# Layer 1's group statistics measured on each evicted pack instead of on the tile that comes back from HBM

## The chip, the cores and the metric

The kernel runs on the eight cores of one Trainium2 chip, two images per core, with no exchange between cores. Its time is that of the slowest core, in microseconds on the device. The engines are TensorE (PE), VectorE (DVE), ScalarE (ACT), GpSimd (POOL) and SyncE (SP, which issues most DMAs; ScalarE issues the others). Each executes its instructions in order and waits for the others on semaphores.

## The reference

```python
def _gn(v, G=32, eps=1e-5):            # 32 groups of 16 channels
    g = v.reshape(B_, G, C_ // G, H_, W_)
    return ((g - mean(g)) / sqrt(var(g) + eps)).reshape(v.shape)
# layer 0: keys = softmax over the 4096 pixels of K_w (49 x 512) applied to _gn(x);
#   filters (512 x 7 x 7) = _gn(x) times keys; conv0_w, layer norm, ReLU, conv1_w;
#   depthwise 7 x 7 convolution of _gn(x) with them, one filter per image and channel
x = x + _L0_conv_ref(_gn(x), ...)
# layer 1: A = WA y + bA, Bm = softmax(WB y + bB, axis=1), Vm = softmax(WV y + bV, axis=1)
#   gd = A Bm^T over the pixels; Z = gd Vm; out = WR Z + bR,  with y = _gn(x)
x = x + _L1_conv_ref(_gn(x), ...)
```

The input is (16, 512, 64, 64) in fp32. The change is at the border of the two: the group statistics of layer 1 are those of the result of layer 0.

## The kernel before

An image has 512 channels, four tiles of 128 partitions, with 4096 pixels each. The depthwise convolution of layer 0 runs on TensorE as products with Toeplitz matrices. For it a channel's pixels are spread over 32 partitions (phases), so that a partition block of four channels and four such blocks side by side, a pack, hold 16 channels in a 128 x 512 tile. There are 32 packs per image, 8 per channel tile. One pack is 72 matmuls. For each pack:

- SyncE fetches the filters' rows two packs at a time (`fetch_filters`, L586 to L592); VectorE builds the Toeplitz matrices by four copies (`build(k)`, L1382 to L1397) into one of two buffers, TW and VB, so build k waits until pack k-2 is done. The first build waits for `raw_first`, eight transfers of which SyncE issues the first four and ScalarE the other four.
- TensorE multiplies (L1691) into one of four banks; ScalarE evicts the bank with scale and bias in four pieces (L1010) into one of four slots (`evicted(s)`, two in YS and two in N) and issues the store to HBM (L1014, `convolved`).
- The layout changes on the way: `fetch_y` (L993 to L1000) brings half a channel tile back from HBM into X in the layout of layer 1 (one channel per partition). ScalarE issues it at position 6 and 9 of eight packs, after waiting until the stores have landed. The last tile comes in three parts, the last of them issued half by SyncE (L641) and half by ScalarE.

VectorE measures the groups of layer 1 on the tile that came back (`measure_x1`, L1404, eight bn_stats at L1207 in two halves, at the fifth and sixth pack after the tile), aggregates them (L1112), and a pair of small matmuls by the matrix GM (L1551, L1553) and another (L1559) spread them over the channels of a group. `spread_in`, `variance`, ScalarE's `root` (L856) and `scale_out` follow in later packs; the scales of tile t are there at pack 8t+18.

Then layer 1's input is split in fp16 halves, piece by piece (piece m is 512 pixels, m of 32, eight per tile). `high(i, m)` on ScalarE (L862) normalizes into fp16; for m below 16 it writes an fp32 copy too, for the others GpSimd does (`normalize`, L716 and L728). `low(i, m)` subtracts one from the other, on GpSimd for m below 10 (`SHARED`, L750) and on VectorE for the rest (L1178). The copies have four slots, so copy m waits for low m-4. `HIGHS_AT` puts highs 0 to 7 behind the evictions of packs 19 to 26, and 8 to 15 in pairs behind packs 28 to 31.

After the last pack TensorE computes layer 1's products for tiles 0 and 1: five blocks in full banks, of which the fourth needs the last eviction, then twelve partial products (`partial(j)`, L1730 and L1715) whose results ScalarE copies away (L1035), with the five blocks of tile 2 after the eighth. A high follows each copy. Meanwhile VectorE measures tile 3, and its statistics go through TensorE behind the eleventh partial. Behind the twelfth copy ScalarE makes tile 3's highs; then the blocks of 128 pixels follow, 32 of them, each with a softmax and an attention step (L1704, L1708) four blocks later.

The weights of layer 1 are loaded by SyncE at k = 17 (L628) and split by VectorE at k = 19 and 20 (L1431, L1434); the first high waits for the split. The input rows of the last pack lie in the region of N that tile 2 of layer 1 gets later. Three splits of the bias (L1231 to L1234) are made at k = 6, 7 and 8 of image 0, and the filters of tiles 2 and 3 are spread by VectorE at k = 4 and 10 (L1372).

## Time and profile before

| | |
|---|---|
| time, median of 3 runs | 784.77 us (783.18 to 785.19) |
| profiled execution | 785.55 us; span of the slowest core (3) 783.8 us |
| spans of the eight cores | 773.5 to 783.8 us |
| TensorE busy | 605.0 us (77%), weight loads 498.8 us beside it |
| VectorE, ScalarE, GpSimd busy | 530.5, 406.0, 210.0 us |
| DMA | 143.36 MB, mean 183 GB/s |
| convolution packs (L1691), image 0 and 1 | from 137.96 and 496.23 us on |

The profiled execution lies 0.8 us over the median of the runs; about 1.8 us of it lie outside the span. The page divides the span in 40 slices of 19.6 us:

```profile
PE   0234772999899977899777593699698998699995
PEld 0234771999889944566343592699697994366641
DVE  4775864576788836999687765455567774684396
ACT  0767772233356766866766564132335587496500
POOL 2787150000012214622775301000001123452200
PEclk9966895899999998899999896799899999889998
DMA  8845896679986540390599899699997744000038
GB/s 264 312 174 205 236 247 172 177 211 226 246 188 160 123 134 1 134 340 12 142 259 271 298 322 250 200 264 237 269 249 153 169 110 124 1 2 1 1 148 281
```

Each digit is the busy share of a slice in tenths. The convolution of image 0 is in slices 8 to 15 and that of image 1 in slices 26 to 33 (counted from one); TensorE is at 9 in most of them, and the DMA engines too in the first half.

### The profile page before, as it was taken

How to read it: one execution, taken by the hardware profiler on the slowest of the kernel's cores; microseconds unless marked ns; L12 is line 12 of the kernel's file. 1: busy time of each engine (PE TensorE's matmuls, PEld its weight loads, DVE VectorE, ACT ScalarE, POOL GpSimd, SP SyncE). 2: the span in 40 equal slices, each digit the busy share in tenths (PEclk: the TensorE clock that was granted, in tenths of full speed). 3: DMA queues.
4: the chain of work that ended last, by engine and by line, in shares of the span. 5: the costliest groups of instructions: out<-in, count | busy, mean ns of one | idle time of the engine just before them, and what ended most of it. 6: DMA issues, size and time to landing. Idle time of an engine off the chain costs nothing.

```text
span 783.8 us, 19332 instructions; the slowest of 8 cores (773.5 to 783.8 us)
## 1 busy us (share of the span) xinstructions
PE 605.0 (77%) x7832; PEld 498.8 (64%) x7832; DVE 530.5 (68%) x1057; ACT 406.0 (52%) x891; POOL 210.0 (27%) x206
## 2 busy tenths in 40 slices
PE   0234772999899977899777593699698998699995
PEld 0234771999889944566343592699697994366641
DVE  4775864576788836999687765455567774684396
ACT  0767772233356766866766564132335587496500
POOL 2787150000012214622775301000001123452200
PEclk9966895899999998899999896799899999889998
DMA  8845896679986540390599899699997744000038
GB/s 264 312 174 205 236 247 172 177 211 226 246 188 160 123 134 1 134 340 12 142 259 271 298 322 250 200 264 237 269 249 153 169 110 124 1 2 1 1 148 281
DMA packets 146473, 143.36 MB, mean 183 GB/s; under 512 B 41808, under 2 KB 128336, under 8 KB 141136
## 3 DMA queue, kind: packets, MB, share of 16 engines
q1 hardware_dynamic: 103600, 109.89, 47.8%
q10 hardware_dynamic: 42784, 32.24, 16.8%
q8 instruction: 62, 1.02, 0.6%
q14 instruction: 27, 0.22, 0.1%
HBM read 81.27 MB, written 60.82 MB: 181 GB/s over the span
## 4 chain that ended last, share of the span: by engine, by line
PE 37%; DMA 18%; DVE 17%; ACT 12%; issue 5%; ACTq 5%; SPq 3%; POOL 1%; DVEq 0%; POOLq 0%
PE bank L1715 14%; PE bank L1691 13%; DMA TW<-convolved 5%; DMA X<-convolved 5%; DVE N L1521 4%; ACTq L1000 4%; ACT N L860 3%; PE bank L1616 3%; DMA convolved<-N 3%; ACT N L1010 2%; PE bank L1636 2%; DVE N L1166 2%; DVE TW L1397 2%; PE bank L1704 2%; DMA X<-x 2%
## 5 line engine op out<-in xcount | busy, mean ns | idle before, releaser
L1715 PE MATMUL bank<-N 128*128 128x384 f16 x768 | 149.4, 343 | 12.4 <-DVE N L1178 7.1
L1691 PE MATMUL bank<-X,TW 128*128 128x120 f16 (+1 forms) x2016 | 124.9, 226 | 32.2 <-DVE TW L1397 32.1
L1691 PEld LDWEIGHTS bank<-X,TW 128*128 128x128 f16 x2016 | 121.3, 102 | 33.8 <-issue 33.8
L1691 PE MATMUL bank<-X,VB 128*128 128x120 f16 (+1 forms) x2016 | 119.3, 221 | 5.2 <-issue 3.5
L1691 PEld LDWEIGHTS bank<-X,VB 128*128 128x128 f16 x2016 | 115.8, 99 | 5.5 <-issue 5.5
L1715 PEld LDWEIGHTS bank<-N 128*128 128x128 f16 x768 | 78.2, 102 | 62.3 <-issue 9.5
L750 POOL TENSOR_TENSOR N<-N 128x512 f16<-128x512 f32 x20 | 24.1, 1205 | 297.8 <-ACT N L860 297.8
L1207 DVE BATCH_NORM_STATS2 ST<-X 128x6 f32<-128x512 f32 x128 | 80.4, 679 | 21.4 <-DMA X<-convolved 17.5
L860 ACT ACTIVATE N<-X,NRM 128x512 f32<-128x512 f32 (+1 forms) x96 | 72.8, 805 | 40.0 <-DMA convolved<-N 14.5
L1010 ACT ACTIVATE YS<-bank,VB 128x128 f32<-128x128 f32 x128 | 48.1, 455 | 79.7 <-PE bank L1691 79.7
L1010 ACT ACTIVATE N<-bank,VB 128x128 f32<-128x128 f32 x128 | 48.0, 453 | 75.9 <-PE bank L1691 45.3
L1397 DVE COPY TW<-RAW 32x1536 f16<-32x1536 f16 x88 | 50.4, 573 | 43.2 <-DMA RAW<-filters 23.4
L1796 PE MATMUL bank<-VB,XS 128*128 128x512 f32 x128 | 62.8, 630 | 14.8 <-DVE RAW L1514 11.8
L1064 ACT ACTIVATE TW<-TW,NM 128x128 f32<-128x128 f32 x128 | 50.0, 391 | 31.8 <-DVE NM L1477 31.1
L1397 DVE COPY VB<-RAW 32x1536 f16<-32x1536 f16 x88 | 50.5, 574 | 18.3 <-PE bank L1691 12.8
L758 POOL TENSOR_SCALAR TW<-TW,RR 128x128 f32<-128x128 f32 x64 | 38.5, 602 | 73.4 <-DVE RR L1460 73.4
L1796 PEld LDWEIGHTS bank<-VB,XS 128*128 128x128 f32 x128 | 22.1, 195 | 50.8 <-DVE RAW L1514 26.5
L897 ACT ACTIVATE XS<-bank 128x1024 f16<-128x1024 f16 x32 | 32.4, 1023 | 24.7 <-PE bank L1616 24.7
L1616 PE MATMUL bank<-IDh,N 128*128 128x128 f16 x512 | 42.2, 231 | 2.0 <-DVE TW L1184 1.5
L1636 PE MATMUL bank<-TW,XS 128*128 128x98 f16 (+1 forms) x512 | 29.8, 201 | 8.7 <-DVE TW L1296 5.2
L1616 PEld LDWEIGHTS bank<-IDh,N 128*128 128x128 f16 x512 | 32.9, 104 | 2.9 <-issue 1.4
L1474 DVE SCALAR_TENSOR_TENSOR TW<-bank,B 128x384 f32<-128x384 f32 x40 | 22.0, 549 | 18.7 <-PE bank L1715 18.5
(173 smaller groups left out, 1038.4 us busy)
## 6 DMA issues: line engine op xcount, KB each, us to landing
X<-x SPq DMA_DIRECT2D x16, 1024.0 KB, 15.8
X<-convolved ACTq DMA_DIRECT2D x56, 256.0 KB, 6.7
X<-normalized SPq DMA_DIRECT2D x6, 2016.0 KB, 19.8
RAW<-filters SPq DMA_DIRECT2D x160, 60.0 KB, 4.1
normalized<-N SPq DMA_DIRECT2D x4, 2304.0 KB, 8.8
normalized<-N SPq DMA_DIRECT2D x8, 1152.0 KB, 15.8
convolved<-YS ACTq DMA_DIRECT2D x32, 256.0 KB, 3.9
convolved<-N ACTq DMA_DIRECT2D x32, 256.0 KB, 5.0
```

The costliest lines, as they stand in the source:

```text
L758: pool.tensor_scalar(AE[:, s, 2 * MID:], AE[:, s, 2 * MID:], RR[:, s, 1:2], None, ALU.mult).then_inc(v_scaled, 1)
L860: return act.activation(o, x, ACT.Identity, scale=NRM[:, 0, t:t + 1], bias=NRM[:, 1, t:t + 1])
L897: act.activation(XT[:, nt % NR, :], half[T_BANK[nt % NR]], ACT.Copy).then_inc(t_read[0], 1)
L1010: act.activation(evicted(s)[:, at], bank[k % B_RING][:, at], ACT.Identity, scale=SCM[:, n:n + 1], bias=MCM[:, n:n + 1]).then_inc(ys_ready, 1)
L1064: act.activation(AE[:, s, at], TB[:, s, at], ACT.Exp, bias=NM[:, s, m:m + 1], accum_out=SS[:, s, m:m + 1]).then_inc(exp_done, 1)
L1207: v.bn_stats(ST[:, t, k, :], X[:, t, k * CHUNK:(k + 1) * CHUNK]).then_inc(stats, 1)
L1397: v.tensor_copy(bass.AP(into, g * PHASES * tp + t_at + g * SH, [[tp, PHASES], [TOEP, PACK], [ROWS * GC * SH, 2 * FB], [GC * SH, ROWS], [1, ...
L1616: mm = pe.transpose(half[T_BANK[nt % NR]][:, a:a + P], pixels(0, t, nt, lo), IDh[:, :])
L1636: mm = pe.matmul(bank[4][:, t * 2 * KK:t * 2 * KK + n], XT[:, nt % NR, a:a + P], EX[:, nt, :, :].rearrange("p h k -> p (h k)")[:, 0:n], st ...
L1691: mm = pe.matmul(o, lhs, rhs, start=(n == 0 and wl == 0 and xl == 0), stop=(n == len(blocks) - 1 and wl == 1))
L1715: mm = pe.matmul(o, pixels(1, t, nt, lo), wt[:, t, :], start=(fresh and t == tiles[0] and lo == 0 and wt is W1h), stop=(last and t == tile ...
L1796: pe.matmul(bank[O_BANK[k % 4]][:, :], GT[:, t * P:(t + 1) * P], V[:, j * CHUNK:(j + 1) * CHUNK], start=True, stop=True).then_inc(o_done, 1)
```

## The change

A pack holds exactly one group of 16 channels, so VectorE takes the statistics of pack k-3 from its evicted slot in its iteration k (`measure_pack`), aggregates one iteration later, and sums over all 128 partitions by the matrix ONE. For each tile this gives eight groups side by side, on which the mean, the spread, the root and the scale are computed in one go; the matrix OWN then picks for each channel its own group. An eviction now waits also until the slot's previous content is measured. The scales of tile t are made at pack 8t+13. Highs 0 to 18 follow one by one behind packs 13 to 31, each waiting for its tile to have come back. Of the first sixteen fp32 copies ScalarE makes the even ones and GpSimd the odd ones; GpSimd makes sixteen lows. The statistics of tile 3 are taken from the last packs, and go through TensorE ahead of the first partial product and behind the second. The weights of layer 1 are loaded at k = 12 and split at 15 and 16; the rows of the last pack move to the place where they lay and are fetched at k = 20, after the split. The bias splits move by one pack. The first build waits for the two transfers of each of its four parts, which SyncE and ScalarE issue in turn.

```diff
-MEASURE_AT = 5
-MEAN_AT, VAR_AT = 2 * PPT - 2, 2 * PPT + 1
+MEASURE_LAG = 3
+MEAN_AT = PPT + MEASURE_LAG - 1
+SPREAD_AT, VAR_AT, SCALE_AT = MEAN_AT + 1, MEAN_AT + 2, MEAN_AT + 3
 CENTRE = KK // 2
 Y_HALF = PPT // 2
 Y_FIRST, Y_SECOND = PPT - 2, PPT + 1
-HIGHS_AT = {2 * PPT + 3 + m: (m,) for m in range(CHUNKS)} | {
-    3 * PPT + 4 + m: (CHUNKS + 2 * m, CHUNKS + 2 * m + 1) for m in range(CHUNKS // 2)}
+HIGHS_AT = {SCALE_AT + m: (m,) for m in range(PACKS - SCALE_AT)}
+EARLY_HIGHS = PACKS - SCALE_AT
...
-SHARED, LOWS_MEANWHILE, LOWS_AFTER = CHUNKS + 2, 2, 2
+SHARED = 2 * CHUNKS
-LOWS_LEFT = 3
-TILE2_PART, MEAN_PART, SPREAD_PART = 7, 10, 10
-ACT_PIECES = 2 * CHUNKS
+TILE2_PART, SPREAD_PART, ROOT_PART = 7, 1, 3
+ACT_COPIES = CHUNKS
-BIAS_AT = (6, 7, 8)
+BIAS_AT = (5, 6, 7)
+W1_LOAD_AT, W1_HIGH_AT, LAST_ROWS_AT = 12, 15, 20
...
+def act_copies(m):
+    return m < 2 * CHUNKS and m % 2 == 0
+def copies_until(m):
+    acts = min(m, 2 * CHUNKS - 1) // 2 + 1
+    return acts if act_copies(m) else m + 1 - acts
...
-            return CT + 1, N[:, 2 * PHASED:3 * PHASED], 0
+            return CT + 1, N[:, 3 * PHASED:3 * PHASED + 2 * CT * QKV], 0
...
-                    fetch_rows(PACKS - 1, 1)
...
-                for g in range(GC // 2):
+                for g in range(0, GC, 2):
                     for h in range(2):
-                        sp.dma_start(filters_in_slot(0, 1, g, h), filters_stored(0, 1, g)).then_inc(raw_first, 16)
...
-                    if i and k + WHOLE[1] * X_PACKS < PACKS:
+                    if i and k + WHOLE[1] * X_PACKS < PACKS - 1:
                         fetch_rows(k + WHOLE[1] * X_PACKS, 1)
+                    if k == LAST_ROWS_AT:
+                        sp.wait_ge(w1_split, i + 1)
+                        apart(sp)
...
-                    if k == 2 * PPT + 1:
+                    if k == W1_LOAD_AT:
...
-                if ph == 0:
+                if ph == (t < 2):
                     pool.wait_ge(norm_ready, scales(i, 1, t))
+                    apart(pool)
+                    pool.wait_ge(x1_landed[t], x1_whole(i, t))
                     apart(pool)
...
-                    pool.wait_ge(xn_act, i * ACT_PIECES + m + 1)
-                    apart(pool)
+                    if act_copies(m):
+                        normalize(i, m + 1)
+                        pool.wait_ge(xn_act, i * ACT_COPIES + copies_until(m))
+                        apart(pool)
+                    else:
+                        pool.wait_ge(xn_pool, i * (OUTS - ACT_COPIES) + copies_until(m))
+                        apart(pool)
                     pool.wait_ge(hi_ready, i * 32 + m + 1)
                     low(i, m)
-                for m in range(ACT_PIECES, (CT - 1) * CHUNKS + NR):
+                for m in range(SHARED, (CT - 1) * CHUNKS + NR):
...
             def high(i, m):
                 t, ph = divmod(m, CHUNKS)
                 if ph == 0:
                     act.wait_ge(norm_ready, scales(i, 1, t))
+                    apart(act)
+                    act.wait_ge(x1_landed[t], x1_whole(i, t))
                 if m == LAST + CHUNKS // 2:
                     act.wait_ge(lo_ready, (i + 1) * LAST)
-                if m < ACT_PIECES:
-                    if m == 0:
-                        act.wait_ge(w1_split, i + 1)
-                        apart(act)
+                if act_copies(m):
                     if m >= NR:
...
                     if c >= Y_RING:
                         act.wait_ge(y_out[s], (c // Y_RING) * 16)
+                        apart(act)
+                        act.wait_ge(pack_measured, c - Y_RING + 1)
...
-                root(CT - 2, 1)
                 fetch_y(CT - 1, PPT - 2, PPT, range(GC // 2))
-                for m in range(2 * CHUNKS, 2 * CHUNKS + 2):
+                for m in range(EARLY_HIGHS, EARLY_HIGHS + 2):
                     high(i, m)
                 for j in range(PARTIAL):
                     act.wait_ge(part_done, i * PARTIAL + j + 1)
                     act.activation(PART[j], bank[P_BANK[j % 2]][:, 0:QKV], ACT.Copy, scale=1.0 / W_SCALE
                                    ).then_inc(part_read, 1)
-                    if j < CHUNKS - 2:
-                        high(i, 2 * CHUNKS + 2 + j)
-                    if j == SPREAD_PART:
-                        root(CT - 1, 1)
+                    if EARLY_HIGHS + 2 + j < LAST:
+                        high(i, EARLY_HIGHS + 2 + j)
+                    if j == ROOT_PART:
+                        root_of_packs()
                 for m in range(LAST, LAST + AHEAD):
                     high(i, m)
...
+            def measure_pack(i, k):
+                v.wait_ge(ys_ready, (i * PACKS + k + 1) * PACK)
+                v.bn_stats(ST[:, k // PPT, k % PPT, :], evicted(k % Y_RING)).then_inc(pack_measured, 1)
+            def aggregate_pack(i, k):
+                v.wait_ge(pack_measured, i * PACKS + k + 1)
+                ch.step(v.bn_aggr(MVP[:, k % PPT, :], ST[:, k // PPT, k % PPT, :]))
+            gmp, dfp, vap, rop, y0p, ttp = (PS[:, j, :] for j in range(6))
+            def packs_mean_in():
+                nonlocal averages
+                averages += 1
+                v.wait_ge(dve, ch.n)
+                v.sem_inc(stats_in, 1)
+            def packs_spread_in():
+                v.wait_ge(stats_pe, 2 * averages - 1)
+                mean = bank[7][:, 0:PPT]
+                ch.step(v.tensor_scalar(gmp, mean, 1.0 / P, None, ALU.mult))
+                ch.after(v.scalar_tensor_tensor(out=dfp, in0=mean, scalar=1.0 / P, in1=MVP[:, :, 0],
+                                                op0=ALU.mult, op1=ALU.subtract))
+                ch.after(v.tensor_tensor(dfp, dfp, dfp, ALU.mult))
+                v.sem_inc(stats_in, 1)
+            def packs_variance():
+                v.wait_ge(stats_pe, 2 * averages)
+                v.tensor_scalar(vap, bank[7][:, PPT:2 * PPT], 1.0 / P, EPS, ALU.mult, ALU.add).then_inc(var_ready, 1)
+            def packs_scale_out(t):
+                v.wait_ge(root_ready, averages)
+                ch.after(v.reciprocal(y0p, rop))
+                ch.after(v.scalar_tensor_tensor(out=ttp, in0=y0p, scalar=-0.5, in1=y0p, op0=ALU.mult, op1=ALU.mult))
+                ch.after(v.tensor_tensor(ttp, ttp, vap, ALU.mult))
+                ch.after(v.scalar_tensor_tensor(out=NP[:, 0, :], in0=ttp, scalar=1.5, in1=y0p, op0=ALU.add, op1=ALU.mult))
+                ch.after(v.scalar_tensor_tensor(out=NP[:, 1, :], in0=gmp, scalar=-1.0, in1=NP[:, 0, :],
+                                                op0=ALU.mult, op1=ALU.mult))
+                ch.after(v.tensor_tensor(NPM[:, :, :], NP[:, :, :], OWN[:, :].unsqueeze(1).to_broadcast([P, 2, PPT]), ALU.mult))
+                ch.after(v.tensor_reduce(NRM[:, :, t], NPM[:, :, :], AX.X, ALU.add))
+                v.sem_inc(norm_ready, 1)
...
+                        if k == 0:
+                            v.wait_ge(raw_first[g], (i + 1) * 2 * 16)
...
-                    if t and MEASURE_AT <= n < MEASURE_AT + 2:
-                        measure_x1(t - 1, range((n - MEASURE_AT) * 4, (n - MEASURE_AT) * 4 + 4))
+                    if k >= MEASURE_LAG:
+                        measure_pack(i, k - MEASURE_LAG)
+                    if tile_at(k, SPREAD_AT) is not None:
+                        packs_spread_in()
+                    if k > MEASURE_LAG and (k - MEASURE_LAG) % PPT != 0:
+                        aggregate_pack(i, k - MEASURE_LAG - 1)
                     if tile_at(k, MEAN_AT) is not None:
-                        mean_in(tile_at(k, MEAN_AT), 1)
-                    if tile_at(k, VAR_AT - 1) is not None:
-                        spread_in(tile_at(k, VAR_AT - 1), 1, 1.0)
+                        aggregate_pack(i, k - MEASURE_LAG)
+                        packs_mean_in()
                     if tile_at(k, VAR_AT) is not None:
-                        variance(tile_at(k, VAR_AT), 1, 1.0)
-                    if tile_at(k, VAR_AT + 1) is not None:
-                        scale_out(tile_at(k, VAR_AT + 1), 1)
-                    if k == 2 * PPT + 3:
+                        packs_variance()
+                    if tile_at(k, SCALE_AT) is not None:
+                        packs_scale_out(tile_at(k, SCALE_AT))
+                    if k == W1_HIGH_AT:
                         v.wait_ge(w1_in, (i + 1) * 32)
                         ch.step(v.tensor_scalar(W1h, W1f, W_SCALE, None, ALU.mult))
-                    if k == 2 * PPT + 4:
+                    if k == W1_HIGH_AT + 1:
                         v.wait_ge(dve, ch.n)
                         ch.after(v.scalar_tensor_tensor(out=W1l, in0=W1f, scalar=W_SCALE, in1=W1h, op0=ALU.mult, op1=ALU.subtract))
                         v.sem_inc(w1_split, 1)
-                spread_in(CT - 2, 1, 1.0)
+                measure_pack(i, PACKS - 3)
+                aggregate_pack(i, PACKS - 4)
+                measure_pack(i, PACKS - 2)
+                aggregate_pack(i, PACKS - 3)
                 v.wait_ge(lo_ready, i * LAST + SHARED)
-                for m in range(SHARED, SHARED + LOWS_MEANWHILE):
-                    low(i, m)
-                variance(CT - 2, 1, 1.0)
-                for m in range(SHARED + LOWS_MEANWHILE, SHARED + 2 * LOWS_MEANWHILE):
-                    low(i, m)
-                scale_out(CT - 2, 1)
-                for m in range(SHARED + 2 * LOWS_MEANWHILE, (CT - 2) * CHUNKS):
-                    low(i, m)
-                for m in range((CT - 2) * CHUNKS, (CT - 2) * CHUNKS + LOWS_AFTER):
-                    low(i, m)
-                measure_x1(CT - 1, range(8))
-                norm(CT - 1, 1, lambda step: low(i, (CT - 2) * CHUNKS + LOWS_AFTER + step))
-                for m in (LAST, LAST + 1, LAST - LOWS_LEFT):
+                low(i, SHARED)
+                measure_pack(i, PACKS - 1)
+                aggregate_pack(i, PACKS - 2)
+                aggregate_pack(i, PACKS - 1)
+                packs_mean_in()
+                low(i, SHARED + 1)
+                low(i, SHARED + 2)
+                packs_spread_in()
+                low(i, SHARED + 3)
+                packs_variance()
+                low(i, SHARED + 4)
+                packs_scale_out(CT - 1)
+                for m in range(SHARED + 5, LAST + 2):
...
+            def packs_mean():
+                nonlocal averages
+                averages += 1
+                pe.wait_ge(stats_in, 2 * averages - 1)
+                pe.matmul(bank[7][:, PPT:2 * PPT], ONE[:, :], MVP[:, :, 1], start=True, stop=False, skip_group_check=True)
+                pe.matmul(bank[7][:, 0:PPT], ONE[:, :], MVP[:, :, 0], start=False, stop=True,
+                          skip_group_check=True).then_inc(stats_pe, 1)
+            def packs_spread():
+                pe.wait_ge(stats_in, 2 * averages)
+                pe.matmul(bank[7][:, PPT:2 * PPT], ONE[:, :], PS[:, 1, :], start=False, stop=True,
+                          skip_group_check=True).then_inc(stats_pe, 1)
...
-                    if tile_at(k, MEAN_AT) is not None:
-                        average_mean(GM, tile_at(k, MEAN_AT), 1)
-                    if tile_at(k, MEAN_AT + 1) is not None:
-                        average_spread(GM, tile_at(k, MEAN_AT + 1), 1)
+                    if tile_at(k, MEAN_AT - 1) is not None:
+                        packs_mean()
+                    if tile_at(k, SPREAD_AT - 1) is not None:
+                        packs_spread()
...
+                packs_mean()
                 pe.wait_ge(b1_split, 1)
                 for j in range(PARTIAL):
                     partial(j)
...
-                    if j == MEAN_PART:
-                        average_mean(GM, CT - 1, 1)
                     if j == SPREAD_PART:
-                        average_spread(GM, CT - 1, 1)
+                        packs_spread()
                 for nt in range(NT):
```

MVP, PS, NP and NPM are small tiles of eight columns in free space behind the Toeplitz matrices in VB.

## Rows read from the trace of the kernel before

**Rows 1.** Waits of TensorE, 130 to 292 us (image 0): us in total, times, longest.
```profile
PE bank L1691 <- DVE TW L1397: 13.5, 3, 9.6
PE bank L1691 <- ACT N L1010: 1.8, 2, 0.9
```

**Rows 2.** Waits of TensorE, 484 to 661 us (image 1).
```profile
PE bank L1691 <- DVE TW L1397: 18.6, 5, 10.6
PE bank L1691 <- DVE VB L1397: 0.9, 1, 0.9
```

**Rows 3.** Timeline of TensorE, image 0: start, length, instructions, [idle before <-releaser].
```profile
137.96 6.19 PE L1691 MATMUL bank<-X,TW 128*128 128x128 f16 x72 [9.59 <-DVE TW L1397]
...
198.77 4.20 PE L1691 MATMUL bank<-X,TW 128*128 128x128 f16 x72 [2.10 <-DVE TW L1397]
```

**Rows 4.** Timeline of VectorE, image 0.
```profile
176.57 2.30 DVE L1397 COPY TW<-TW 32x1536 f16<-32x1536 f16 x4 [1.80 <-PE bank L1691]
178.91 1.13 DVE L1372 COPY N<-FR 128x672 f16<-128x672 f16 x4
...
193.94 2.47 DVE L1207 BATCH_NORM_STATS2 ST<-X 128x6 f32<-128x512 f32 x4 [3.01 <-DMA X<-convolved]
...
201.27 0.37 DVE L1112 BATCH_NORM_AGGREGATE MV<-ST 128x2 f32<-128x48 f32 x1
...
206.46 0.16 DVE L1121 TENSOR_SCALAR NS<-bank 128x1 f32<-128x1 f32 x1
...
223.20 1.76 DVE L1434 SCALAR_TENSOR_TENSOR N<-N 128x1536 f16<-128x1536 f32 x1
```

**Rows 5.** Timeline of TensorE, image 1.
```profile
564.57 5.82 PE L1691 MATMUL bank<-X,TW 128*128 128x128 f16 x72 [2.19 <-DVE TW L1397]
...
603.37 5.62 PE L1691 MATMUL bank<-X,TW 128*128 128x128 f16 x72 [3.81 <-DVE TW L1397]
```

**Rows 6.** Timeline of TensorE, end of image 0's convolution.
```profile
277.91 4.06 PE L1715 MATMUL bank<-N 128*128 128x384 f16 x24
285.22 1.82 PE L1715 MATMUL bank<-N 128*128 128x384 f16 x6 [3.25 <-ACT N L1010]
...
292.14 0.32 PE L1730 MATMUL bank<-B1P,SEL 128*128 128x384 f16 x1 [1.81 <-ACT RAW L1035]
...
310.99 4.98 PE L1715 MATMUL bank<-N 128*128 128x384 f16 x15 [3.56 <-DVE N L1178]
318.95 0.46 PE L1704 MATMUL bank<-TW 128*128 128x128 f32 x2 [2.99 <-ACT TW L1047]
```

**Rows 7.** Timelines of VectorE and GpSimd, a collision and none.
```profile
231.44 3.13 DVE L1397 COPY TW<-TW 32x1536 f16<-32x1536 f16 x4
...
234.60 2.47 DVE L1207 BATCH_NORM_STATS2 ST<-X 128x6 f32<-128x512 f32 x4
...
232.41 1.15 POOL L750 TENSOR_TENSOR N<-N 128x512 f16<-128x512 f32 x1 [2.78 <-ACT N L860]
236.46 1.16 POOL L750 TENSOR_TENSOR N<-N 128x512 f16<-128x512 f32 x1 [2.89 <-ACT N L860]
```

**Rows 8.** DMA issues by line: KB each, median us to landing.
```profile
N<-w1T SPq DMA_DIRECT2D x2, 768.0 KB, 8.2
```

**Rows 9.** Timeline of ScalarE (ACTq: its DMA issues), both images.
```profile
277.11 3.61 ACTq L1000 DMA_DIRECT2D X<-convolved  x4
...
283.69 1.48 ACT L1010 ACTIVATE N<-bank,VB 128x128 f32<-128x128 f32 x4
...
308.70 2.93 ACT L860 ACTIVATE N<-X,NRM 128x512 f16<-128x512 f32 x4 [0.75 <-DVEq L1150]
...
316.98 0.81 ACT L860 ACTIVATE N<-X,NRM 128x512 f16<-128x512 f32 x1 [2.89 <-DVE N L1178]
...
594.92 1.52 ACT L860 ACTIVATE N<-X,NRM 128x512 f32<-128x512 f32 x2 [0.59 <-ACT N L1010]
```

**Rows 10.** Timeline of SyncE, end of image 0's convolution.
```profile
288.13 1.35 SPq L641 DMA_DIRECT2D X<-convolved  x2
```

44 lines of the change are left out of this document (24 added, 20 removed).

## Prediction

> **What bounds the kernel now.** I read the list of waits of TensorE first, because TensorE is the busiest engine and the change touches almost nothing that it executes. In the convolution of image 0 it waits 13.5 us in 3 places for VectorE's Toeplitz builds and 1.8 us in 2 places that the profile ascribes to an eviction [rows 1]; in image 1 it is 18.6 us in 5 places, and 0.9 us before a build into VB [rows 2]. Then the timeline of TensorE shows where they are. The largest, 9.59 us before the first pack, is the start of the stage. From there to the fifteenth pack are 60.81 us; take off the 2.10 us gap and the 1.99 us by which the first pack is slow (6.19 against 4.20 us), and 14 packs take 56.7 us, 4.05 us each [rows 3]: the stage is bound by TensorE except at the gaps. The timeline of VectorE says why there is a gap: it stands 3.01 us before the group statistics, until the convolved tile has come back from HBM, with the next build queued behind it [rows 4]. In image 1 the same places cost 2.19 and 3.81 us, and the matmuls after them run slow: 5.82 and 5.62 us for a pack instead of 4.20 [rows 5].
>
> The second loss is the tail of the stage. Call T0 the end of the last pack (277.91 in image 0) [rows 6]. The fourth start block of layer 1 waits 3.25 us for the last eviction, the third partial product (T0+14.2) waits 1.81 us, tile 3's matmuls start at T0+33.1 after 3.56 us for tile 3's lows, and the first attention step comes at T0+41.0. After that the image goes on at a pace that this change leaves alone, so what is won at T0+41.0 is won at the end of the image.
>
> **The change, part by part. The start.** The first build waits for its own group's two transfers and not for all eight. Four copies take 2.31 us [rows 4], so at best three of them, 1.73 us, move ahead of the last landing; at worst nothing. The transfers are issued in turn, so half of them should land about 1 us early: I take 0.9 us per image, 1.8 us in all.
>
> **The measurement in the convolution.** What goes: the gaps 3.9 us (13.5 less 9.6) and 1.8 us in image 0; in image 1 2.19, 3.81 and 0.9 us, and the slow matmuls behind them, 1.62 and 1.42 us. Together 5.7 + 9.9 = 15.6 us. The waits of image 1 for the filters' rows (the rest of the 18.6) stay.
>
> What comes on VectorE: the same 32 bn_stats of about 0.62 us (2.47 us for four), one per pack; 32 aggregations in place of 4; per tile three small operations, one, and seven instead of five. An aggregation of eight chunks took 0.37 us and a small operation some 0.16 [rows 4]; one chunk lies between these, and I take 0.2, near the small operation, since it reads six numbers. An ordinary pack then costs VectorE 2.31 + 0.62 + 0.2 + gaps, 3.2 of 4.05 us. A build may start when the pack two before is done and is needed one pack later, so 1.7 us of backlog is free. The taps (1.13 us), the biases and the split of the weights (1.76 us) each fit into that.
>
> What does not fit is the new handshake. TensorE asks for the means right after pack 9 of a tile's count, one pack earlier against VectorE's loop than before, and stands in its queue until VectorE, in its iteration 10, has built, measured and aggregated twice: 2.31 + 0.62 + 0.45 + about 0.3 for the semaphores, 3.7 us after the pack before, of 4.05. That just holds for tiles 1 and 2. For tile 0 the 1.13 us of taps [rows 4] come on top: 4.8 us, so TensorE loses 0.8 us, in both images. Behind its wait stand all the matmuls of the next pack, behind them ScalarE's eviction.
>
> GpSimd now gets 16 lows and 8 of the copies during the packs, where it had 10 lows. A build that took 2.31 us alone took 3.13 us with a low of 1.15 us beside it [rows 4, 7]. I find this on about 7 of the 20 lows of both images, so 0.3 us per GpSimd operation on average; with some 28 operations (4 copies of tile 2 among them) in 19 packs it is 0.4 us per pack, and with the small operations spread over the packs (0.3) and the weights (0.15) VectorE comes to about 4.0 of 4.05 us. That is thin. I charge 0.8 us per image for the first handshake, 0.7 for the two others, 1.0 for backlog that exceeds its 1.7 us: 2.5 us per image, 5.0 in all, with bounds of 0.8 (no collision matters) and 12 (each pack from the thirteenth on 0.3 us too long) per image. On this the Trainium skill speaks against the change: "SBUF — State Buffer", section "Who interferes with whom", says that a VectorE copy in a two-port mode and any GpSimd instruction take one shared port pair as a lock, and the later one waits for the whole of the other. The 0.82 us of [rows 4, 7] agree with a block of this kind. If each GpSimd operation met one, the result would be the slow rival below.
>
> **The weights of layer 1** are loaded five packs sooner and needed four packs sooner; VectorE waits for them with builds behind it. They took 8.2 us to land [rows 8], against some 20 us from issue to need in image 0. In image 1 this is the stretch in which the tile's rows, filters and stores fill the queues; 1 MB more there puts SyncE's later filters back by up to 4 us at the 240 GB/s or so that the page shows for those slices. I charge 1 us (bounds 0 and 6, four of landing and two of a build). The last pack's rows now wait for the split in SyncE's queue at its twentieth turn; behind it stands only the fetch of filters, which waits for a later build anyway: nothing. Taking these rows out of the start costs and gives nothing.
>
> **ScalarE in the packs.** An eviction takes 1.48 us, a high with its copy 1.52, so either about 0.75 [rows 9]. From pack 13 it makes one high per pack and a copy at every second one, 3.0 us with its store against 4.05; the two fetches of a tile (up to 3.61 us with their issue, and waits for the stores) use up the rest. Its new waits (a landed tile, a measured pack four back) hold only evictions, and TensorE needs a bank four packs later: 12 us of cover. If it is gone, each us of it is one of TensorE. I charge nothing, bound 3 us.
>
> **The tail.** At pack 31 ScalarE no longer makes two highs with copies per pack. Pack 30 is evicted by T0-2.5, the four fetches take 3.6 us, a high 0.75, so the last eviction ends at T0+4.1 where it ended at T0+7.3, and the fourth block has almost no wait. Its store must land before the last fetches can be issued: 2.96 us from the end of the eviction to the issue, as before (285.17 to 288.13) [rows 9, 10], then 2.0 us for the issue, two highs and a copy: the third partial product starts at T0+11.2 instead of 14.2. Ten partials and tile 2's blocks took 307.43-292.14-0.57 = 14.7 us: T0+25.9, plus 1.0 us for matmuls that run slow after the gap (as the 1.82 us of 285.22 for six, hidden so far under a wait) [rows 6]. The statistics of tile 3 are done some 10 us before that, so the 3.56 us for them go; but ScalarE starts tile 3's highs only behind the last partial's copy, and the first needs 0.5 + 0.75 + 0.7 us until its low is there. From the first high to the first attention step were 318.95-308.70 = 10.25 us, 2.89 of which were a wait for lows of tile 2 that are done early now [rows 6, 9]. So the first attention step comes at T0+26.9+0.5+7.4 = 34.8 instead of 41.0: 6.3 us per image, 12.6 in all (bounds 3 and 8 per image: nothing but the earlier eviction, or no slow stretch).
>
> **The sum.** 1.8 + 15.6 - 5.0 - 1.0 + 12.6 = 24.0 us. The profiled execution took 785.55 us (span 783.8), which gives 761.5; it lies 0.8 us over the median 784.77, so I predict 761 us.
>
> **The rivals.** *VectorE becomes the bound of the packs.* If from pack 13 on it needs 4.35 us instead of 4.05, 19 packs of two images lose 11.4 us instead of 3.4 charged for collisions and backlog: 769 us. For it speaks the occupation of 4.0 worked out above; against it that four bn_stats with a GpSimd low beside them took the usual 2.47 us [rows 7]. *The tail stays.* If stores and fetches at the end take what they took and the highs of tile 3 behind the partials are all that counts, only 3 us per image come from it: 768 us. *Everything hides:* no collision reaches TensorE and no slow stretch, 24.0 + 3.4 + 2 + 1: 754 us. *Slower:* each GpSimd operation holds one VectorE operation up by 0.85 us. 28 of them over 19 packs are 1.25 us, so a pack takes 3.2 + 1.25 + 0.45 = 4.9 us, and two images lose (4.9-4.05) x 38 = 32.3 us against the 30.0 us that the start, the gaps and the tail give (1.8 + 15.6 + 12.6). With tile 0's handshakes (1.6 us) that is 785.55 + 32.3 - 30.0 + 1.6 - 0.8 = 789 us; it turns negative from 4.84 us per pack on. Against it: 7 of 20, not 20 of 20.
>
> **The numbers.** Forecast case, 755 to 767 us: 0.56. VectorE bound: 0.20. Tail stays: 0.08. Everything hides: 0.08. Slower: 0.05. A case where gains and losses cancel: 0.03. Two executions of this kernel differ by up to 0.25%, so 0.3% (2.4 us) is what can be told from no change. Faster 0.92, same 0.03, slower 0.05. The range of 8 in 10 takes in the VectorE case: 752 to 774 us.
>
> **What would show it.** Right: no wait of VectorE for the convolved tile and no gap of 2 to 4 us before the fourteenth to sixteenth packs; the first handshake with a gap of about 0.8 us; packs 4.05 us apart; last eviction at about T0+4, tile 3's first matmuls near T0+29, first attention step near T0+35. Wrong: packs from 13 on spaced over 4.2 us with TensorE waiting for builds of 3 us; VectorE standing before the weights' split; the third partial product still at T0+14.

## The result: half a per cent faster, and the profile after

| | us |
|---|---|
| after, median of 14 runs | 781.69 (778.64 to 825.53) |
| before, median of 14 runs on the same chip | 785.45 |
| ratio, with its 95% interval | 0.9951 (0.993 to 0.9973) |
| forecast | 761, range 752 to 774 |
| profiled execution of after | 782.9, span 781.2 (core 1) |

Both medians take in slow runs, two of after and one of before, in which the cores of one die run at a lower granted clock; the ratio goes by the fast runs alone.

The change gains 3.8 us where 24 were forecast. The first section of the page of after shows how little the sums of work say about this: no engine's share of the span moved by more than some four points.

```profile
PE 603.3 (77%) x7832; PEld 498.2 (64%) x7832; DVE 546.9 (70%) x1118; ACT 396.5 (51%) x875; POOL 242.5 (31%) x234
```

What tells is where TensorE stands. I cut both traces at the same marks and took the mean of all eight cores: the end of the channel-sums product (A), the first pack (B), the end of the last pack (T0, read as the start of layer 1's first product), the first attention step (E). "Gaps" is TensorE's idle time between B and T0; "builds" the time in VectorE's Toeplitz builds.

| image 0 / image 1, us | before | after | gain of both |
|---|---|---|---|
| start, A to B | 9.14 / 9.61 | 12.37 / 14.55 | -8.2 |
| packs, B to T0 | 141.09 / 147.32 | 143.60 / 148.70 | -3.9 |
| gaps in the packs | 6.07 / 9.70 | 7.83 / 11.13 | |
| tail, T0 to E | 40.62 / 39.87 | 34.22 / 33.11 | +13.2 |
| builds | 73.2 / 73.6 | 82.6 / 80.4 | |

The three stages add up to +1.1 us; the mean span of the cores fell by 2.2 us (778.7 to 776.5). The other 1.1 us lie behind image 1's first attention step, from which the program took 97.1 us to its end before and 96.0 after; why is not shown. So one term came as forecast (the tail) and two went the other way.

Each column is one execution. How far such a number moves by itself can be seen from the experiments: the mean span of the cores lay between 761.1 and 766.5 us in the four executions of experiment 5, and the start of image 1 took 8.76 to 10.25 us in the eleven kernels that share it. A difference of one or two us in one stage of one pair of kernels is not clear by itself.

TensorE's timeline of after, core 1: start us, length, engine, line, operation, tiles, [idle before it <-releaser]. The lines answer to [rows 3, 5, 6].

```profile
141.13 5.85 PE L1783 MATMUL bank<-X,TW 128*128 128x128 f16 x72 [11.99 <-DVE TW L1479]
...
239.25 5.82 PE L1783 MATMUL bank<-X,TW 128*128 128x128 f16 x72 [1.93 <-DVE TW L1479]
...
277.34 5.82 PE L1783 MATMUL bank<-XS,TW 128*128 128x128 f16 x72 [2.77 <-DVE TW L1479]
...
287.03 5.04 PE L1807 MATMUL bank<-N 128*128 128x384 f16 x30
...
297.73 0.32 PE L1822 MATMUL bank<-B1P,SEL 128*128 128x384 f16 x1 [2.90 <-ACT RAW L1070]
...
315.39 2.61 PE L1807 MATMUL bank<-N 128*128 128x384 f16 x15 [2.01 <-DVE N L1260]
320.78 0.46 PE L1796 MATMUL bank<-TW 128*128 128x128 f32 x2 [2.78 <-ACT TW L1082]
```

The first line is the lost start: 11.99 us against 9.59 [rows 3]. The next two are gaps that stand at other packs than before, again for builds and again with slow matmuls behind them: 5.82 us for 72 instead of 4.20, at a mean granted clock of 0.71 instead of 1.00. From 287.03, which is T0, the tail goes as forecast.

**The start.** VectorE's timeline and SyncE's (SPq: DMA issues), core 1 of after:

```profile
138.68 2.31 DVE L1479 COPY TW<-RAW 32x1536 f16<-32x1536 f16 x4 [9.18 <-DMA RAW<-filters]
131.18 2.21 SPq L627 DMA_DIRECT2D RAW<-filters  x4
133.43 3.69 SPq L607 DMA_DIRECT2D RAW<-filters  x8
137.23 3.65 SPq L609 DMA_DIRECT2D RAW<-filters  x8
```

SyncE issues the filters in turn: the first pack's (131.18 to 133.39), then those of pack 1 (133.43 to 137.12). The build begins at 138.68 in one block of four, later than the last issue of pack 1's filters, not in pairs as the first ones land. The diff shows why. It takes the branch for `k == 0` out, and what follows, `if k == 1 or k % PAIR == 0`, is true for 0 as well: the first build now waits first of all for `raw_in[0]`, the eight transfers of pack 1.

**The packs.** VectorE's and GpSimd's timelines, core 1 of after, the approach to the second handshake:

```profile
211.50 3.75 DVE L1479 COPY VB<-TW 32x1536 f16<-32x1536 f16 x4
...
215.97 3.31 DVE L1479 COPY TW<-RAW 32x1536 f16<-32x1536 f16 x4
211.45 1.16 POOL L773 TENSOR_TENSOR N<-N 128x512 f16<-128x512 f32 x1 [4.87 <-ACT N L888]
212.59 1.07 POOL L751 TENSOR_SCALAR N<-X,NRM 128x512 f32<-128x512 f32 x1
214.82 1.44 POOL L773 TENSOR_TENSOR N<-N 128x512 f16<-128x512 f32 x1 [1.16 <-ACT N L888]
```

Two builds that take 2.31 us alone take 3.75 and 3.31 us, with three GpSimd operations beside them. The page on "SBUF — State Buffer" of the Trainium skill, section "Who interferes with whom", has the port pair that VectorE shares with GpSimd as a lock. The build of 211.50 agrees with it: its first copy is issued 0.05 us behind a GpSimd operation, takes 1.52 us where the last two take 0.55, and ends 0.41 us behind that operation. TensorE pays at once; its timeline there:

```profile
215.39 4.20 PE L1783 MATMUL bank<-X,VB 128*128 128x128 f16 x72 [1.69 <-DVE VB L1479]
220.33 0.39 PE L1649 MATMUL bank<-VB,ONE 128*128 128x8 f32 x2 [0.74 <-DVEq L1207]
```

A wait for the late build, then one for the means (L1207), which VectorE could only give behind the next lengthened build.

Where the gaps stand says more. VectorE's timeline, core 1 of after:

```profile
209.59 1.76 DVE L1512 SCALAR_TENSOR_TENSOR N<-N 128x1536 f16<-128x1536 f32 x1
...
235.09 0.17 DVE L1234 TENSOR_REDUCE NRM<-VB 128x2 f32<-128x16 f32 x1
235.48 3.62 DVE L1479 COPY TW<-TW 32x1536 f16<-32x1536 f16 x4 [0.22 <-DVE NRM L1234]
```

On every core the three largest gaps before packs of image 0 stand before packs 17, 22 and 30. VectorE has the second part of the weights' split (1.76 us) ahead of build 17, and the seven small operations of a scale (233.62 to 235.26 us here, 1.6 us) ahead of builds 22 and 30, and on this core each of these builds is then lengthened too (3.75, 3.62 and 4.09 us). So it is an iteration with a lump of extra work and a lengthened build that reaches TensorE. VectorE as a whole was not full: from pack 13 to the last pack it was busy for 0.85 / 0.79 of the time (0.76 / 0.72 before; mean of the cores).

In image 1 a second cause meets the first:

```profile
569.29 2.30 DVE L1479 COPY TW<-TW 32x1536 f16<-32x1536 f16 x4 [3.27 <-DMA TW<-filters]
...
582.14 2.31 DVE L1479 COPY TW<-RAW 32x1536 f16<-32x1536 f16 x4 [3.38 <-DMA RAW<-filters]
585.50 0.59 PE L1649 MATMUL bank<-VB,ONE 128*128 128x8 f32 x2 [3.20 <-DVEq L1207]
586.38 6.75 PE L1783 MATMUL bank<-X,TW 128*128 128x128 f16 x72
```

VectorE stands twice for filters from HBM, the means come 3.20 us late, and the pack behind them takes 6.75 us.

### The profile page after: what moved, and what is told of

It reads as the page before. It is cut to its first block, busy times and chain, and to the rows that moved or that the text cites. A ratio compares the mean times of both kernels' runs of the same rounds, so it can differ in the third digit from the quotient of the medians.

```text
span 781.2 us, 19418 instructions; the slowest of 8 cores (771.4 to 781.2 us)
## 1 busy us (share of the span) xinstructions
PE 603.3 (77%) x7832; PEld 498.2 (64%) x7832; DVE 546.9 (70%) x1118; ACT 396.5 (51%) x875; POOL 242.5 (31%) x234
## 4 chain that ended last, share of the span: by engine, by line
PE 48%; DVE 23%; DMA 10%; ACT 9%; SPq 4%; issue 3%; ACTq 1%; DVEq 0%; POOLq 0%
PE bank L1783 23%; PE bank L1807 14%; DVE TW L1479 4%; DVE N L1598 4%; PE bank L1708 3%; DVE N L1251 3%; DVE VB L1479 3%; DMA TW<-convolved 2%; SPq L609 2%; PE bank L1728 2%; DMA X<-x 2%; DMA XS<-convolved 2%; DMA RAW<-filters 2%; PE bank L1796 2%; DVE RAW L1591 2%
## 5 line engine op out<-in xcount | busy, mean ns | idle before, releaser
L1807 PE MATMUL bank<-N 128*128 128x384 f16 x768 | 145.1, 337 | 4.0 <-DVE N L1260 4.0
L1783 PEld LDWEIGHTS bank<-X,TW 128*128 128x128 f16 x2016 | 123.2, 103 | 35.6 <-issue 35.6
L751 POOL TENSOR_SCALAR N<-X,NRM 128x512 f32<-128x512 f32 x32 | 33.7, 1058 | 201.4 <-DMA X<-convolved 172.4
L888 ACT ACTIVATE N<-X,NRM 128x512 f16<-128x512 f32 (+1 forms) x80 | 62.3, 807 | 57.0 <-DMA convolved<-N 17.7
L1479 DVE COPY TW<-RAW 32x1536 f16<-32x1536 f16 x88 | 55.4, 630 | 49.7 <-DMA RAW<-filters 25.4
L773 POOL TENSOR_TENSOR N<-N 128x512 f16<-128x512 f32 x32 | 40.1, 1254 | 96.7 <-ACT N L888 96.7
L1479 DVE COPY VB<-RAW 32x1536 f16<-32x1536 f16 x88 | 54.3, 617 | 13.3 <-PE bank L1783 10.7
L1289 DVE BATCH_NORM_STATS2 ST<-X 128x6 f32<-128x512 f32 x64 | 41.0, 678 | 3.2 <-DMA X<-x 2.6
```

What stands on the lines that cost most here:

```text
L773: pool.tensor_tensor(phased(1, t, ph, 1), by_tile(slot(m)), phased(1, t, ph, 0), ALU.subtract).then_inc(lo_ready, 1)
L888: return act.activation(o, x, ACT.Identity, scale=NRM[:, 0, t:t + 1], bias=NRM[:, 1, t:t + 1])
L1289: v.bn_stats(ST[:, t, k, :], X[:, t, k * CHUNK:(k + 1) * CHUNK]).then_inc(stats, 1)
L1479: v.tensor_copy(bass.AP(into, g * PHASES * tp + t_at + g * SH, [[tp, PHASES], [TOEP, PACK], [ROWS * GC * SH, 2 * FB], [GC * SH, ROWS], [1, ...
L1783: mm = pe.matmul(o, lhs, rhs, start=(n == 0 and wl == 0 and xl == 0), stop=(n == len(blocks) - 1 and wl == 1))
L1807: mm = pe.matmul(o, pixels(1, t, nt, lo), wt[:, t, :], start=(fresh and t == tiles[0] and lo == 0 and wt is W1h), stop=(last and t == tile ...
```

## The experiments

Each is one edit; three groups ran on three chips (1 to 4, 5 to 8, 9 to 12), each beside its own runs of the kernel before. So totals of different groups are compared by their ratio to before. Stage numbers are means of eight cores as above.

**1. The first build's wait.**

```
-                    if k == 1 or k % PAIR == 0:
+                    if k == 1 or (k and k % PAIR == 0):
```

> The changed kernel with the first build waiting only for its own rows: the condition 'k == 1 or k % PAIR == 0' is true for k = 0 as well, so the changed kernel's first build also waits for the eight transfers of packs 1 and the first pair. From the end of the channel sums' product to the first pack the changed kernel took 12.4 and 14.6 us (mean of eight cores, images 0 and 1), the kernel before 9.1 and 9.6 us. If that wait is the reason: 8.4 and 9 us here and the whole 7 to 9 us shorter than the changed kernel, 773 us. If instead the interleaved issue of the transfers makes them land late, the start stays at 12 and 14 us and the time at 781 us.

776.51 us, ratio 0.987 (0.9822 to 0.9918). VectorE and TensorE, core 4:

```profile
132.84 1.13 DVE L1479 COPY TW<-RAW 32x1536 f16<-32x1536 f16 x2 [4.77 <-DMA RAW<-filters]
134.49 1.14 DVE L1479 COPY TW<-RAW 32x1536 f16<-32x1536 f16 x2 [0.52 <-DMA RAW<-filters]
135.77 6.75 PE L1783 MATMUL bank<-X,TW 128*128 128x128 f16 x72 [8.07 <-DVE TW L1479]
```

The build now goes in two halves, each as its filters land. The start is 8.28 / 9.98 us: 4.1 and 4.6 us less than in after, in image 0 the 0.9 us less than before that was forecast. The packs do not get shorter (144.30 / 151.62 against 143.60 / 148.70): image 1's take 2.9 us more, so of 8.7 us won at the start some 5 to 6 are left in the total. In these packs VectorE waits 16.9 us for filters from HBM, against 7.1 in after (mean of the cores); that this takes the 2.9 us is likely, not shown. Experiments 2 to 7 and 9 to 12 are built on this kernel.

**2. The weights of layer 1 loaded later again.**

```
-W1_LOAD_AT, W1_HIGH_AT, LAST_ROWS_AT = 12, 15, 20
+W1_LOAD_AT, W1_HIGH_AT, LAST_ROWS_AT = 17, 19, 24
```

> As e1, but the weights of layer 1 are loaded at k = 17 and split at 19 and 20 as in the kernel before, and the last pack's rows are fetched at k = 24. If the earlier load pushes the filters back in image 1 (VectorE waited 3.3 and 3.4 us for them behind it), these two waits go and the convolution of image 1 is 3 to 5 us shorter than in e1, the whole 770 us. If those waits come from the density of the queues anyway, it is within 1 us of e1.

776.65 us, 0.9857 (0.9807 to 0.9907). The packs of image 1 are 3.1 us shorter (148.48), their gaps 9.77 instead of 12.82; image 0 moves by 0.8 us (143.49). VectorE's waits for filters in image 1 fall from 16.9 to 9.9 us, so the early load did push them back. The total does not show it beyond its interval.

**3. All copies of the packs on ScalarE, none on GpSimd.**

```
-ACT_COPIES = CHUNKS
+ACT_COPIES = 2 * CHUNKS
...
-    return m < 2 * CHUNKS and m % 2 == 0
+    return m < 2 * CHUNKS
```

> As e1, but ScalarE makes all sixteen of the first fp32 copies and GpSimd none of them; GpSimd keeps its sixteen lows. If GpSimd's operations beside the builds are what takes the convolution's gain (builds 80 to 84 us per image against 70 to 73 before), builds fall by about a third of that, to 77 us, and the convolutions by 2 to 3 us each: 768 us. If ScalarE is then short (3.4 us of work per pack and two fetches per tile), its evictions come late and the whole stays at 773 us or above.

776.38 us, 0.9868 (0.9823 to 0.9913). The builds lose 3.5 / 3.6 us and the packs 1.5 / 2.4 us, but the first attention step comes 1.7 us later after T0 in image 0 (36.04 against 34.31), where ScalarE pays part of it back. The total shows no gain; 768 us were expected if the copies' collisions were what counts.

**4. GpSimd's operations kept in number, but on 16 of 512 columns.**

```
+                n = 16 if m < SHARED else CHUNK
-                pool.tensor_scalar(slot(m), piece(t, ph), ...
+                pool.tensor_scalar(slot(m)[:, 0:n], piece(t, ph)[:, 0:n], ...
...
-                pool.tensor_tensor(phased(1, t, ph, 1), by_tile(slot(m)), phased(1, t, ph, 0), ...
+                pool.tensor_tensor(few[1], slot(m)[:, 0:16], few[0], ...
```

> As e1, but GpSimd's lows and copies during the packs work on 16 of their 512 columns (that part of layer 1's input is left out). If the collisions between GpSimd and VectorE's builds are the reason that the convolutions did not get shorter, builds are back at 71 us per image, the gaps before packs and before the statistics' product nearly vanish, and the convolutions take 133 to 136 us in image 0 and 142 in image 1, some 8 and 5 us less than in e1: about 760 us. If the handshake itself or the DMA queues are the reason, the convolutions shrink by less than 2 us.

767.56 us, 0.977 (0.9709 to 0.9832), 9.0 us under experiment 1 on the same chip. The builds go from 82.8 / 80.3 to 72.3 / 72.3 us, the packs from 144.30 / 151.62 to 134.10 / 146.26, the gaps of image 0 from 8.16 to 0.61. VectorE and GpSimd of core 5, and TensorE's waits from 142 to 286 us (us in total, times, longest):

```profile
207.23 2.35 DVE L1480 COPY VB<-TW 32x1536 f16<-32x1536 f16 x4
210.31 2.27 DVE L1480 COPY TW<-RAW 32x1536 f16<-32x1536 f16 x4
207.92 0.51 POOL L775 TENSOR_TENSOR N<-N 128x16 f16<-128x16 f32 x1 [5.83 <-ACT N L889]
208.42 0.75 POOL L752 TENSOR_SCALAR N<-X,NRM 128x16 f32<-128x16 f32 x1
...
PE bank L1823 <- ACT RAW L1071: 5.3, 1, 5.3
PE bank L1650 <- DVEq L1208: 0.5, 1, 0.5
```

The same builds beside the same number of GpSimd operations take 2.35 and 2.27 us, and in the packs of image 0 no wait for a build is left. Image 1 is different: its gaps only fall from 12.82 to 9.42 us and its packs to 146.26 us where 142 were expected, and VectorE still waits 17.1 us for filters there (mean of the cores). The GpSimd operations take 0.31 and 0.71 us in the mean here, against 1.28 and 1.04 in after, so this run takes away the length of the collisions and not their number. Of what the packs gain, 3.1 us in image 0 and 1.1 us in image 1 are lost again behind them: tile 3's blocks start 32.01 / 28.90 us after T0 instead of 28.92 / 27.85, since the third partial product waits 5.3 us for ScalarE, whose evictions and fetches did not get shorter with the packs.

**5. The handshake one pack later.**

```
-SPREAD_AT, VAR_AT, SCALE_AT = MEAN_AT + 1, MEAN_AT + 2, MEAN_AT + 3
+SPREAD_AT, VAR_AT, SCALE_AT = MEAN_AT + 2, MEAN_AT + 3, MEAN_AT + 4
...
-                    if tile_at(k, MEAN_AT - 1) is not None:
+                    if tile_at(k, MEAN_AT) is not None:
```

> As e1, but TensorE asks for a tile's means one pack later (behind pack 10 of the tile's count, not 9), and everything that follows is a pack later: scales at pack 8t+14, 18 highs in the packs. In e1 TensorE stood before this product for 1.0 to 1.8 us in image 0 and 4 to 6 us in image 1. If the early request is a cost of its own, these waits go and the convolutions are 1 and 3 us shorter, the whole 772 us. If the request only shows a backlog of VectorE that the next build would show anyway, the waits move to the builds and the convolutions stay within 1 us of e1's 144.3 and 151.6 us.

769.86 us, 0.9764 (0.972 to 0.9808), against 0.987 for experiment 1. The packs are 4.9 / 2.9 us shorter (139.43 / 148.73) though the builds are as slow as ever (81.9 / 80.6): the collisions are there, and TensorE pays less for them. The gaps behind the scale step move with it: on all eight cores they now stand before packs 23 and 31 of image 0, not 22 and 30. TensorE and VectorE of core 3, the tail:

```profile
276.53 5.04 PE L1807 MATMUL bank<-N 128*128 128x384 f16 x30
...
289.38 0.59 PE L1656 MATMUL bank<-VB,ONE 128*128 128x8 f32 x2 [5.18 <-DVEq L1217]
288.23 0.69 DVE L1260 TENSOR_TENSOR N<-N 128x512 f16<-128x512 f32 x1 [7.88 <-ACT N L888]
```

The price: one high fewer is made in the packs, so VectorE stands 7.88 us for a high of ScalarE before the low that its program has ahead of the last tile's spread, and TensorE, which asks for the spread behind the second partial product, waits 5.18 us; the first attention step comes at T0+36.3 in image 0 instead of 34.3.

**6. Tile 3's highs put behind the eighth to tenth partials.**

```
-                for m in range(LAST, LAST + AHEAD):
-                    high(i, m)
+                    if j >= PARTIAL - 1 - AHEAD and j < PARTIAL - 1:
+                        high(i, LAST + j - (PARTIAL - 1 - AHEAD))
```

> As e1, but ScalarE makes the first three highs of tile 3 behind the ninth to eleventh partial product and not behind the twelfth. If ScalarE's order is what holds tile 3's blocks 28.9 us after the last pack and the first attention step 34.3 us after it, they come at 26.5 and 31.5 us, 2 to 3 us earlier in each image, and the whole is 771 us. If the statistics or the fetched tile come later than that, ScalarE stands in its queue with the partial's copies behind it and nothing or less is gained.

775.42 us, 0.9831 (0.9783 to 0.9879). The first attention step comes at T0+32.16 / 31.18 instead of 34.31 / 33.24, 2.1 us earlier in each image; the total's interval overlaps experiment 1's.

**7. Experiments 1, 2, 3, 5 and 6 together.**

> The mends together: the first build's own wait, the weights late, all sixteen first copies by ScalarE, the handshake a pack later, tile 3's highs among the partials. If they add: e1's 776.5 less 3 (weights, image 1), 3 to 4 (copies), 0 to 4 (handshake) and 5 (tail): 762 to 766 us. If they fall on the same slack (ScalarE now has a copy at every pack and VectorE is still at 0.95 of a pack) they give half of that, 770 us.

770.42 us, 0.9761 (0.9724 to 0.9798): no better than experiment 5 without three of the edits. Image 1 does well (packs 146.33, first attention step at T0+31.54), image 0 pays with its tail: 35.36 us, against 33.67 in experiment 12, which differs from this kernel by experiment 3's copies alone.

**8. The kernel before, its GpSimd lows on 16 columns.**

```
-                pool.tensor_tensor(phased(1, t, ph, 1), by_tile(slot(m)), phased(1, t, ph, 0), ...
+                pool.tensor_tensor(few[1], slot(m)[:, 0:16], few[0], ...
```

> The kernel before with GpSimd's ten lows in the packs working on 16 of 512 columns (that part of layer 1's input is left out). If collisions cost TensorE only where VectorE has no slack left, as I now think, the convolutions of before stay at 141 and 147 us, because their gaps come from the tile's return, and the time moves by less than 2 us, though builds fall from 73 to 71 us per image. If each collision costs its length anywhere, the time falls by 4 us.

786.93 us, 0.9973 (0.9942 to 1.0004). The builds lose 2.5 / 2.9 us, the packs 1.4 us in image 0 and nothing in image 1 (139.70 / 147.64). Taking the collisions away is worth 9.0 us in the changed kernel and at most 4.6 us here (0.58%, the end of the interval), possibly nothing. There are fewer of them here, though: 20 operations against 58, and 5.4 us of builds against 18.5. Per us of build time the packs give 0.2 us here and 0.8 us from experiment 1 to 4.

**9. Experiment 5 with the weights later (experiment 2's edit).**

> e5 (first build's own wait, handshake a pack later) with the weights loaded at k = 17 and split at 19 and 20. Loading them late took 3.1 us off the convolution of image 1 in e2 and 0.8 off that of image 0, but left the total where it was. If that is a real gain, 767 us; if the split now falls on the packs in which GpSimd collides, image 0 gives it back and it stays at 770 us.

768.82 us, 0.9779 (0.9747 to 0.9812). Again 2.9 us less in image 1's packs (145.87), nothing in image 0's, VectorE's waits for filters in image 1 down from 18.6 to 11.8 us, and a ratio that can't be told from experiment 5's.

**10. Experiment 5 with GpSimd on 16 columns (experiment 4's edit).**

> e5 with GpSimd's lows and copies in the packs working on 16 of 512 columns (that part of layer 1's input is left out). If what is left of the gaps in e5's convolution of image 0 (5.0 us, 139.4 us long) is collisions, it is 134 us as in e4, and 142 to 146 in image 1. If the later handshake and the collisions are one effect, because the early request only turned VectorE's backlog into a wait, e10 is not below e4 (134.1 and 146.3 us) and the total is e4's ratio of 0.977 or up to 0.005 below.

766.27 us, 0.9741 (0.971 to 0.9771). Packs 133.85 / 144.91: against experiment 4, which has the handshake early, only 0.25 and 1.35 us less. With the collisions gone the early handshake is worth at most 1.6 us, and with them 7.8 us (experiment 5 against 1). The two costs are largely one. Against experiment 5 the packs are 9.4 us shorter, the tails 3.9 us longer (37.51 / 34.72), and the ratios' intervals overlap: that taking the collisions away still pays in this kernel's time is not shown.

**11. Experiment 5 with all 16 copies on GpSimd.**

```
-ACT_COPIES = CHUNKS
+ACT_COPIES = 0
...
-    return m < 2 * CHUNKS and m % 2 == 0
+    return False
```

> e5 with all of the first sixteen copies on GpSimd and none on ScalarE: eight GpSimd operations of 1.07 us more per image during the packs. If collisions are the cost, builds grow from 82 and 80.5 to 85 and 84 us per image and the convolution of image 0 by 1.5 to 3 us, the total by 3 to 5 us over e5 (0.976 becomes 0.981). If the relief of ScalarE is worth more than that, it is e5's time or less.

777.03 us, 0.9868 (0.9834 to 0.9903), slower than experiment 5 (0.9764). But the packs did not grow (139.32 / 147.76), nor the builds by more than 1.7 us (83.5 / 82.3). The tails are longer by 0.8 and 2.4 us (37.09 / 34.46). The two profiled executions differ by only 1.1 us in the mean span of their cores (767.6 against 766.5). The rest of the 0.0104 in the ratio, some 8 us, does not lie between these two traces: experiment 5's profiled execution was 2.9 us above the mean of its own four, experiment 11's 1.0 us below its own, and the kernel before ran 2.7 us shorter on this chip than on that one. So these profiles can't place what the tails do not hold of the loss, and it stays open. The packs say something all the same: VectorE is fuller here (busy 0.90 / 0.83 from pack 13 on, against 0.88 / 0.81), and TensorE does not lose more by it.

**12. Experiment 9 with tile 3's highs early (experiment 6's edit).**

> e9 and ScalarE's first three highs of tile 3 among the partial products as in e6, where the first attention step came 2.1 us earlier in each image. If it adds to e9, 4 us less than e9: 763 to 766 us and a ratio of 0.971. If the rest of the image is then bound elsewhere, e9's time.

766.45 us, 0.9725 (0.969 to 0.976). It computes all of the reference and beats both kernels: 2.75% under before, and by ratio 2.3% under the change as it was made (0.9725 / 0.9951). Against experiment 9 it is the expected 4 us, though the two intervals touch. The first attention step comes at T0+33.67 / 29.47. TensorE of core 2:

```profile
274.90 5.04 PE L1807 MATMUL bank<-N 128*128 128x384 f16 x30
...
288.04 0.59 PE L1656 MATMUL bank<-VB,ONE 128*128 128x8 f32 x2 [5.46 <-DVEq L1217]
```

The first line is T0, 12 us earlier than in the trace of after (another core, though); the second is the wait that this version still has, 5.46 us for the last tile's spread.

## Why the prediction was wrong

The forecast was wrong: 24.0 us of gain against 3.8. By its own terms, both images together:

| step | forecast | measured |
|---|---|---|
| start | +1.8 | -8.2 |
| packs: 15.6 - 5.0 - 1.0 | +9.6 | -3.9 |
| tail | +12.6 | +13.2 |

**The start failed by a misreading of the diff.** "The first build waits for its own group's two transfers and not for all eight" is true of the lines added, but I did not follow what the removed branch let through for `k = 0`. Experiment 1 takes that one wait out: the start drops by 8.7 us over both images, the total by about 6 of 780 (0.9951 to 0.987). Of the 0.9 us per image forecast for the mended wait, image 0 gained 0.9 and image 1 lost 0.4, which is within what that stage varies by. No view of the kernel before could have shown this; the diff did.

**The packs: right facts, wrong conversion.** Right: VectorE no longer waits for the tile from HBM (5.3 / 9.7 us before, nothing after, mean of the cores); bn_stats costs 0.69 us per pack and an aggregation 0.17 (0.62 and 0.2 taken). Nearly right: the price of a collision. In after the builds are (82.6 + 80.4) - (70.8 + 70.9, experiment 10) = 21.3 us longer for 58 GpSimd operations (29 per image, 28 were taken), 0.37 us each, where 0.3 was taken. The failed term is what this makes of TensorE's time, "2.5 us per image" for handshakes and backlog, of which 1.0 was for backlog. The trace of after has TensorE wait 5.17 / 4.55 us for builds and 1.61 / 4.30 us for the statistics. Taking the collisions away (experiment 4) gives 10.2 and 5.4 us per image of packs; image 0 lies near my upper bound of 12. The working fails at an average. I spread the small operations over the packs as 0.3 us each and the weights as 0.15, and let 1.7 us of backlog take the rest. But the scale is 1.6 us in one iteration and the split 1.76 us in one, and the builds behind them took 3.62 and 3.75 us instead of 2.31; with the measurement these are 6.2 and 6.5 us in a row on core 1, over the 4.05 us by more than the backlog; behind some of the gaps the matmuls then run slow. A mean of 4.0 us per pack was not what failed it: VectorE was busy 0.85 / 0.79 of the time, and in experiment 11, where it is busier still, the packs are as long as in experiment 5. That lump and collision have to meet is what experiments 4 and 10 show (with the same lumps and short collisions no such gap is left in image 0). In image 1 the filters from HBM hold VectorE up as well, and what that takes was not separated from the rest.

**The handshakes.** I charged 0.8 us to the first tile's and 0.7 to the others', as a cost of their own. In image 0 they are late because builds are late: without the long collisions (experiment 4) 0.46 us of waits are left there, of 1.61. In image 1 they stay at 6.3 us in that run, since VectorE is late by its waits for filters. Experiment 5 gains 7.8 us in the packs with collisions there, experiment 10 only 1.6 us without. Largely one effect, which I had split in two; of the halves, the handshake's own waits in image 0 came near the 1.5 us charged (1.61), and the waits for builds were some five times the 1.0 of the backlog. The place missed too: tile 0's wait was to be the large one, but tile 0's were 0.46 and 0.47 us, and those of 0.74 and 3.20 us are tile 1's.

**The weights.** 1 us charged, bounds 0 and 6: experiments 2 and 9 find 3.1 and 2.9 us in image 1's packs, 0.8 and 0.1 in image 0's, so the place was right and the term three times too small in the stage. In the total neither shows.

**ScalarE in the packs**, charged at nothing, while the 1.8 us of such waits in image 0 of the kernel before were counted as gone: in after TensorE waits 0.56 / 1.96 us for evictions in the packs, where it waited 1.71 / 0.25 (mean of the cores). So nothing came of that 1.8 us over both images. In the later kernels single waits of up to 2.3 us are ascribed to one (3.5 us in two in image 1 of experiment 5). Experiment 3 shows the limit: eight more copies per image and its work comes late at T0.

**The tail** came as worked out, step by step: third partial product at T0+10.7 (forecast 11.2), tile 3's blocks at T0+28.4 (28.9 by the same sum), first attention step at T0+33.8 on this core, 34.2 and 33.1 in the means (34.8).

**The rivals.** *VectorE becomes the bound of the packs* (0.20, 769 us) is nearest to what was seen, though the loss came in single gaps and not as 4.35 us in every pack; with the 10 us of the start added to its 769 it would have come to 779. My evidence against it, four bn_stats undisturbed beside a low [rows 7], was sound for bn_stats, which keep their 0.69 us in after too, and said nothing about the builds, which are the larger part. *Slower* needed 0.85 us per GpSimd operation; it is 0.37.

Still open: most of experiment 11's loss, and what the waits for filters cost in image 1.

## What to carry to other kernels

When work moves to an engine that another one waits for, add up each iteration by itself and not the mean of the period: here an engine busy for 0.85 of the time held TensorE up in the few iterations in which a lump of 1.6 to 1.8 us met a lengthened build. Shrinking the disturbing operations at equal count (experiment 4) measures in one run what the disturbance costs, and doing the same to the kernel before (experiment 8) what it cost there. A request across engines wants one step more than the mean time needs: it cost 7.8 us of packs beside collisions and at most 1.6 without. And where a diff removes a branch, walk the values that it had caught through the conditions that are left.
